# One register load per step in place of two on VectorE, in the edge stage of a graph network

**Trace summary.** How to read it: one execution, slowest core, us unless ns; L and a number is a source line. 1 busy time by engine, 2 the same in 40 slices (tenths; PEclk the granted TensorE clock), 3 DMA queues, 4 the chain that set the end, 5 groups by cost and what they waited for, 6 DMA issues and landing times.

```text
span 1445.3 us, 47338 instructions
## 1 busy us (share of the span) xinstructions
PE 1305.7 (90%) x15085; PEld 948.3 (66%) x15085; DVE 1005.4 (70%) x2680; ACT 619.5 (43%) x1068; POOL 819.8 (57%) x810
## 2 busy tenths in 40 slices
PE   1599999999999999999999999999987899999998
PEld 0466555555555655555555655555556899999998
DVE  9877777777767776767777767777756846676564
ACT  1655555555555555555555555555543800000000
POOL 6477777777777777777777777777742200000000
PEclk9599999999999999999999999999987999999999
DMA  2433333233333333323333333333320000000000
GB/s 47 121 66 64 63 62 63 62 63 63 62 62 62 62 62 62 62 62 62 63 62 62 63 62 62 63 62 62 62 34 12 0 3 3 4 4 3 4 3 14
DMA packets 132230, 70.18 MB, mean 49 GB/s; under 512 B 99692, under 2 KB 118771, under 8 KB 132158
## 3 DMA queue, kind: packets, MB, share of 16 engines
q0 software_dynamic: 25088, 38.59, 13.7%
q1 hardware_dynamic: 106306, 29.99, 9.6%
q10 hardware_dynamic: 764, 0.50, 0.1%
HBM read 64.73 MB, written 4.27 MB: 48 GB/s over the span
## 4 chain that ended last, share of the span: by engine, by line
POOL 31%; PE 25%; issue 16%; DMA 14%; DVE 6%; SPq 6%; ACT 1%; POOLq 0%; DVEq 0%; ACTq 0%
POOL work L460 31%; PE psum L1276 19%; DMA work<-q_tab,idx 8%; DMA idx<-idx_d 6%; SPq L363 5%; PE psum L1128 3%; PE psum L1247 2%; DVE stats L658 1%; DVE work L931 1%; ACT C L624 0%; DMA sT<-in_x 0%; SPq L330 0%; PE psum L1258 0%; PE psum L1155 0%; DVE work L719 0%
## 5 line engine op out<-in xcount | busy, mean ns | idle before, releaser
L460 POOL DMA_INDIRECT work<-q_tab,idx x784 | 772.6, 986 | 245.1 <-issue 222.2
L581 ACT ACTIVATE work<-psum 128x500 bf16<-128x500 f32 x392 | 230.1, 587 | 144.6 <-DVE C L810 71.8
L1276 PE MATMUL psum<-sT,C 128*128 128x96 bf16 x6250 | 272.9, 208 | 11.3 <-DVE sT L1016 6.5
L1276 PEld LDWEIGHTS psum<-sT,C 128*128 128x128 bf16 x6250 | 272.2, 99 | 12.0 <-DVE sT L1016 6.8
L810 DVE TENSOR_TENSOR C<-work,C 128x500 bf16 x392 | 168.8, 431 | 142.9 <-issue 136.2
L794 DVE TENSOR_SCALAR work<-iota_c,key 128x500 bf16<-128x500 f16 x784 | 245.2, 375 | 0.0
L1178 PE MATMUL psum<-work 128*128 128x500 bf16 x784 | 239.7, 373 | 0.0
L1155 PE MATMUL psum<-work,w2s 64*128 64x512 f32 x392 | 221.9, 646 | 0.0
L1128 PE MATMUL psum<-identb,work 128*64 128x128 bf16 x2352 | 169.0, 222 | 55.4 <-DMA work<-q_tab,idx 52.2
L1128 PEld LDWEIGHTS psum<-identb,work 128*64 128x64 bf16 x2352 | 138.8, 110 | 104.4 <-DMA work<-q_tab,idx 104.2
L1169 PEld LDWEIGHTS psum<-work 128*65 128x65 f32 x1568 | 108.1, 139 | 149.2 <-issue 148.6
(11 more groups left out here) (149 smaller groups left out, 1001.5 us busy)
## 6 DMA issues: line engine op xcount, KB each, us to landing
work<-rel_d SPq DMA_DIRECT2D x196, 96.0 KB
work<-q_tab,idx POOLq DMA_INDIRECT x784
work<-p_tab SPq DMA_DIRECT2D x392, 12.0 KB
idx<-idx_d SPq DMA_DIRECT2D x196, 2.0 KB
q_tab<-work SPq DMA_DIRECT2D x1, 768.0 KB, 4.9
p_tab<-work SPq DMA_DIRECT2D x1, 768.0 KB, 6.0
q_tab<-work SPq DMA_DIRECT2D x1, 432.0 KB, 4.4
p_tab<-work SPq DMA_DIRECT2D x1, 432.0 KB, 7.3
```

Of the source, the lines that this page charges most:

```text
L460: G.indirect_dma_start(out=gat[:, q, j, :, :].rearrange("p k f -> p (k f)"), out_offset=None, in_=q_tab, in_offset=bass.IndirectOffsetOnAx ...
L581: A.activation(cst[:, u, :], CP[u][:, 0:PCOLS], ACT.Copy).then_inc(cst_made[u], 1)
L1276: last = T.matmul(banks[n][:, o:o + 3 * FEAT], C[:, b * PITCH + m * P:b * PITCH + (m + 1) * P], y3[tp][:, b, :, :].rearrange("p k f -> p ( ...
```

**Old kernel.**

| what | value |
|---|---|
| time, median of 3 | 1445.02 us |
| the profiled execution: time, span | 1447.25 us, 1445.3 us |
| TensorE (PE) busy | 1305.7 us, 90% |
| VectorE (DVE) busy | 1005.4 us, 70% |
| GpSimd (POOL) busy | 819.8 us, 57% |
| ScalarE (ACT) busy | 619.5 us, 43% |
| GpSimd's gathers (L460), share of the chain that ended last | 31% |
| VectorE busy, 400 to 600 us | 142.66 of 200 us |

**Task.**

```python
# layer 0, on h = relu(layernorm(x))
x_j, x_i = x[src], x[dst]
h = relu(concat([x_i, x_j - x_i]) @ W1 + b1)     # 64 -> 64
h = relu(h @ W2 + b2)                            # 64 -> 128
h = relu(h @ W3 + b3)                            # 128 -> 64
m = h @ W4 + b4
s = segment_sum(m, dst); cnt = segment_sum(1, dst)
x = x + s / max(cnt, 1)
# layer 1, on h = relu(layernorm(x))
deg = max(segment_sum(1, src), 1); w = rsqrt(deg[src] * deg[dst])
out = h
for _ in range(10):
    out = 0.9 * segment_sum(w * out[dst], src) + 0.1 * h
x = x + out / gamma
```

**Modification.** The bases of the sums and of the counts of a step come from one load of three neighbouring entries of the table in place of two loads; the entry of the sums moves from place 2 to place 7, so that it stands ahead of the next batch's pair. The load stands behind two operations of VectorE, `onehots_p` and `onehots_s`; for this `onehots_s` moves from the end of the step ahead to the step itself. The runtime checks of the loaded values' bounds are left out, on VectorE and on SyncE; the entries are minima with the last node already.

```diff
@@ SyncE, load
                 base = nc.values_load_multi_w_load_instructions(
-                    tab[0:1, bass.ds(TABC * i + 4, 2)], (mybir.EngineType.SP,), min_val=0, max_val=NODES - 1)[1]
+                    tab[0:1, bass.ds(TABC * i + 4, 2)], (mybir.EngineType.SP,), min_val=0, max_val=NODES - 1,
+                    skip_runtime_bounds_check_because=CLAMPED)[1]
@@ VectorE
-            link(V.tensor_copy(tabN[:, :, 2], bmn[:, :]))
+            link(V.tensor_copy(tabN[:, :, 7], bmn[:, :]))
...
-            def base_of_sums(i):
-                return dve.value_load(tab[0:1, bass.ds(TABC * i + 2, 1)], min_val=0, max_val=NODES - 1)
-
-            def bases_of_counts(i):
+            def node(v):
+                return nc.s_assert_within(v, 0, NODES - 1, skip_runtime_bounds_check_because=CLAMPED)
+
+            def load_bases(at, n):
 
                 return nc.values_load_multi_w_load_instructions(
-                    tab[0:1, bass.ds(TABC * i, 2)], (mybir.EngineType.DVE,), min_val=0, max_val=(NODES - 1) * HI)[1]
+                    tab[0:1, bass.ds(at, n)], (mybir.EngineType.DVE,), min_val=0, max_val=(NODES - 1) * HI,
+                    skip_runtime_bounds_check_because=CLAMPED)[1]
+
+            def bases_for(i):
+
+                if later(i, 2):
+                    sums, *counts = load_bases(TABC * (i - 1) - 1, 3)
+                    return (node(sums), *counts)
+                return (None, *load_bases(TABC * (i - 1), 2))
...
                 if ahead:
                     onehots_p(i + 1, 1 - s, loads)
+                onehots_s(i, s)
+                if later(i, 1):
+                    base = bases_for(i)
                 if later(i, 2):
-                    add_sums(i - 2, base_of_sums(i - 2))
+                    add_sums(i - 2, base[0])
                 if ahead:
                     onehots_lo(i + 1, 1 - s)
                 if later(i, 1):
-                    base = bases_of_counts(i - 1)
-                    add_count(i - 1, 0, base[0])
+                    add_count(i - 1, 0, base[1])
                 if ahead:
                     onehots_c(i + 1, 1 - s, 0)
                     onehots_c(i + 1, 1 - s, 1)
                 if later(i, 1):
-                    add_count(i - 1, 1, base[1])
-                if ahead:
-                    onehots_s(i + 1, 1 - s)
+                    add_count(i - 1, 1, base[2])
```

More of the change, by code:

```diff
@@ L64, in build @@
         TABC = 8
+        CLAMPED = "the table's entries are made on the chip as minima with the last node"
         p_tab = dram("p_tab", (SCOLS, PARTS * HID), BF16)
@@ L848, in edges @@
                 onehots_c(0, 0, 1)
-                onehots_s(0, 0)
                 cleared()
@@ L856, in edges @@
                 step(BATCHES - 1, 1, None)
-                base = bases_of_counts(BATCHES - 1)
+                base = bases_for(BATCHES)
                 for u in range(2):
-                    add_count(BATCHES - 1, u, base[u])
-                for b in (BATCHES - 2, BATCHES - 1):
-                    add_sums(b, base_of_sums(b))
+                    add_count(BATCHES - 1, u, base[1 + u])
+                add_sums(BATCHES - 2, base[0])
+                add_sums(BATCHES - 1, node(load_bases(TABC * BATCHES - 1, 1)[0]))
                 dve.wait_ge(cp_added[1], BATCHES)
```

**Outcome.** The kernel needs nearly the same time, 0.43% less.

The kernel after takes 1437.99 us (median of 20 runs, 1428.64 to 1446.98) against 1444.39 us of the kernel before (20 runs, 1438.64 to 1450.7). The ratio is 0.9957, with a 95% interval of 0.9941 to 0.9973: about 6 us faster. The profiled execution of the kernel after is the slowest of its 20, and shows a span of 1445.1 us; a second one, further down, shows 1431.4 us.

The account below looks back on a forecast made before the run. The prediction took GpSimd's gathers to bound the edge stage, with VectorE's saved time off the path. From 1445 us it took 2 to 3 us for the drain of the last batches, giving 1442.5 us, range 1433 to 1449.

Parts of the forecast that it names:

- GpSimd sets the pace, from gather to gather: Edge stage: 784 gathers busy 772.6 us plus 245.1 us of gaps make the stage, 1017.7 us; GpSimd waits for nobody.
- No gather depends on VectorE, so its idle time is off the path: Edge stage: up to 230 us of VectorE's idle time over 196 steps, none of it on the path.
- A single load behind two operations hides nearly all of VectorE's pauses: VectorE's steps: two pauses, 67.7 and 46.1 us in 97 steps, 1.17 us a step, would be nearly all hidden.
- The lost time off the path costs nothing: VectorE in the edge stage: taking out up to 230 us of idle time changes nothing on the path.
- SyncE's earlier load of the positions gains nothing: SyncE: lost checks bring this load forward, but table rows and indices behind it still wait for TensorE's gathered rows.
- The drain of the last batches brings 2 us: End of the edge stage: last batches drain through VectorE with about two steps, 2 x 1.17, some 2 us saved.
- 36 us of collisions that can't be assigned: Gathers: mean 986 ns against 0.94 us undisturbed, 46 ns each, 36 us in all; a new phase may move part either way.
- The way to slower that was named: Gathers: VectorE's denser operations stretch them by a third more, 12 us, giving 1457 us; chance of slower 0.09.

Follow-up runs that it names:

- the order alone: The kernel before with only the one-hot of the sums moved behind the one-hot of the positions, both loads and all bounds checks kept: 1424.4 us, ratio 0.9890.

**Why the time was in the range and the reasons were not.**

The main cause: the change moves VectorE's operations against the starts of GpSimd's gathers, in two opposite ways, some 16 us faster and some 9 us slower when each is done alone, and the small gain is about what is left. Moving the one-hot of the sums (`onehots_s`) alone takes the low one-hot (the first operation of `onehots_lo`) off the gathers' starts and brings the kernel to 1424.4 us, a ratio of 0.989. With the move, the single load takes away a pause in which a gather used to start, and puts the first addition of counts there: 17.7 us of stretch (time of the gathers over 0.944 us each) stand on the additions with the whole change, 0.4 us with the move alone (180 to 1050 us). Together 1437.99 us are left, a ratio of 0.9957. The stretch of all gathers is 12.1 us with the order alone, 26.9 and 26.6 us in two traces with the whole change, 32.5 and 25.9 us in two traces before.

- *GpSimd sets the pace, from gather to gather.* Right. The gaps ahead of the gathers sum up to 245.1 us before and after, none between two gathers is over 0.32 us, and the kernels that were tried rank in time nearly as in stretch: 7.1 us of stretch in 1421.6 us, 37.6 us in 1449.9 us.
- *No gather depends on VectorE, so its idle time is off the path.* This step failed. No gather waits for a result of VectorE, but one that starts while VectorE runs an operation with two SBUF inputs, or a fast 16-bit comparison, gets longer by what is left of that operation 0.125 us later. With four fifths of the additions' columns left out, the time fell from 1438.0 to 1421.6 us (ratios to the kernel before 0.9957 and 0.9872), although VectorE had waits in each step already; a further operation of 0.69 us with two inputs in VectorE's idle time took 1449.9 us, and one of 0.65 us with one input at the same place 1438.2 us.
- *A single load behind two operations hides nearly all of VectorE's pauses, 1.17 us a step, and the one-hot of the sums no longer waits for TensorE.* Wrong in both halves. From 400 to 900 us the pause ahead of the counts went, but the one ahead of the sums grew from 46.1 us in 98 cases to 67.2 us in 98, so 0.69 of 1.17 us a step are left; and the one-hot's wait for TensorE grew from 21.7 to 77.6 us. The load of three values takes 0.75 us and begins only when that one-hot does (500.90 against 500.76 us in one step), so it stands behind one operation that is running, and the other has long ended.
- *The lost time off the path costs nothing.* With the one-hot moved it was worth having: the pause of 0.7 us ahead of the first addition of counts kept that addition off a gather's start. The single load alone, without VectorE's bounds checks and with the one-hot at its old place, takes 1450.8 us, slower by 0.6%.
- *SyncE's earlier load of the positions gains nothing.* Right: the bounds check left out on SyncE alone gives a ratio of 1.0005 (0.9984 to 1.0027).
- *The drain of the last batches brings 2 us, from the pauses.* Not shown. From the last gather's end to the last addition of sums it took 14.1 and 14.0 us in two traces before, 15.0 and 10.1 us in two after, and that goes with TensorE's granted clock (0.65 and 0.87 from 1060 to 1080 us in the second pair).
- *36 us of collisions that can't be assigned, and of which a new phase of VectorE may move a part either way.* Their size was about right, 32.5 us over 0.944 us each in one trace and 25.9 in another, and the direction was left open. But most of them could be assigned from the trace alone: in the kernel before 17.6 us between 180 and 1050 us stand on the low one-hot, 4.0 us on the comparisons with the keys, 3.8 us on the additions of counts. The way to slower that was named, a third more of them, is near what the load alone does (36.8 us of stretch).

The forecast of 1442.5 us, with 1433 to 1449, held 1437.99 us, but its sum came from the drain; the balance of two shifts of some 16 and 9 us in opposite directions wasn't in it. That they nearly cancel, and the time fell into the range, was luck. What stays open is how the 6 us divide between the gathers and what lies behind them: from the first gather's start to the last one's end two traces of the kernel before take 1011.3 and 1004.7 us, two of the kernel after 1005.7 and 1005.4; behind the last gather it is 377.4 and 376.8 us before, 382.5 and 369.4 after, with 45.2, 44.6, 64.8 and 29.0 us of it at TensorE's half clock.

**What to carry to other kernels.**

Where GpSimd's indirect gathers run back to back, look at what VectorE has in flight at each one's start: the stretch of each gather can be read off the two timelines, and an order or a pause that keeps two-input operations off those starts was worth more here (16 us) than VectorE's saved time. Before a pause on an engine off the critical path is taken out, ask which operation will move into it, and what starts there. Undo each part of such a change by itself: the move alone gave 0.989, the load alone 1.006, and the two together only 0.9957.

**What the runs showed of the hardware.**

- A gather of 128 rows took 0.944 us alone. With a VectorE operation of two SBUF inputs in flight that had begun at least 0.03 us ahead of it, it took longer by what was left of that operation 0.125 us after its start; the rule gave 18.0 us where 17.7 were measured in 121 gathers. Fast 16-bit comparisons with one tensor did the same where they had begun some 0.07 us ahead of it (4.0 us measured in 53 gathers, 4.2 by the rule), and nothing where they began later. A maximum over 500 columns (0.65 us) held none up in 31 cases, and neither did an addition with one input in PSUM, in 12.
- The other way round VectorE loses little: an addition of counts that begins with a gather's start takes 0.47 us in place of 0.41, and a low one-hot that begins 0.2 to 0.6 us into a gather takes 0.69 us as always.
- A two-input operation that was reckoned to stretch a gather by 0.36 us in each step did so by 0.07 us: the steps had settled elsewhere against the gathers.
- A load of one, two and three values into VectorE's registers took 0.32, 0.53 and 0.75 us (medians in the traces before and after).
- At the end of the edge stage TensorE waited 1.7 to 1.9 us for the last gather's rows, and then its granted clock fell from 1.0 to 0.5 (2.4 to 1.2 GHz). In three of the four traces of the kernels before and after it fell 3.7 to 4.5 us behind the last gather, and the drain, up to the last addition of sums, took 14.0 to 15.0 us; in the fourth it fell 12.8 us behind it, when the drain of 10.1 us was over.
